# Reordering a gated feed-forward product: gate times up on GpSimd beside cube and tanh, one plus tanh last on VectorE

**Profile.** The page is one execution under the profiler, slowest core; times in us unless marked ns, Lnnn a source line. Parts: engine busy times, 40 slices in busy tenths (PEclk is TensorE's granted clock), DMA queues, the critical chain, the costliest instruction groups (busy, mean ns, idle before and its releaser), DMA issues.

```text
span 1254.3 us, 22909 instructions
## 1 busy us (share of the span) xinstructions
PE 1162.2 (93%) x8396; PEld 855.9 (68%) x8396; DVE 865.2 (69%) x2239; ACT 759.7 (61%) x1550; POOL 504.5 (40%) x469
## 2 busy tenths in 40 slices
PE   5779899899999999899999999999999999999997
PEld 4668677667776776677776776767756666666666
DVE  7867776687859667585866767487686667677623
ACT  3674366566665566566665655656666555576772
POOL 3534543434443344534443343534434243433343
PEclk8889999999999999999999999999999999999999
DMA  6105011324231043413312133402422033302001
GB/s 153 43 25 185 19 52 59 88 67 118 88 94 48 11 134 102 111 60 89 98 52 68 35 106 116 113 23 68 134 80 65 10 119 102 102 9 66 22 26 51
DMA packets 71535, 94.48 MB, mean 75 GB/s; under 512 B 9984, under 2 KB 57984, under 8 KB 71424
## 3 DMA queue, kind: packets, MB, share of 16 engines
q1 hardware_dynamic: 63760, 86.54, 23.0%
q10 hardware_dynamic: 7664, 6.49, 1.7%
HBM read 48.57 MB, written 44.04 MB: 74 GB/s over the span
## 4 chain that ended last, share of the span: by engine, by line
PE 67%; DVE 18%; DMA 6%; issue 3%; ACT 2%; POOL 2%; SPq 1%; POOLq 0%; DVEq 0%; ACTq 0%
PE bank L927 21%; PE bank L1092 10%; PE bank L1053 10%; PE bank L1002 9%; PE bank L1038 8%; DVE bank L842 4%; PE bank L982 4%; DVE MX L840 3%; DMA QF<-in_L_attn_encodings 3%; DMA QS<-qk_parts 3%; PE bank L1025 2%; DVE A L893 2%; PE bank L992 2%; DVE A L887 1%; POOL A L624 1%
## 5 line engine op out<-in xcount | busy, mean ns | idle before, releaser
L694 ACT ACTIVATE PR<-bank 128x512 f32<-128x512 f32 (+3 forms) x768 | 369.7, 492 | 349.6 <-PE bank L1038 346.4
L624 POOL TENSOR_TENSOR A<-A,U 128x512 f32<-128x512 f32 x128 | 165.6, 1293 | 352.9 <-DVE A L893 352.9
L842 DVE CUSTOM_DVE_ANT_0 bank<-bank,causal 128x128 f32<-128x128 f32 (+3 forms) x512 | 249.0, 493 | 84.4 <-PE bank L1002 81.4
L1002 PE MATMUL bank<-KS,QS 96*128 96x512 bf16 (+3 forms) x768 | 238.9, 333 | 36.8 <-DVE MX L842 15.1
L1092 PE MATMUL bank<-WD,HI 128*128 128x256 f32 x1024 | 255.6, 316 | 17.3 <-POOL LO L629 13.2
L1038 PE MATMUL bank<-QS,KS 99*128 99x512 bf16 (+3 forms) x768 | 254.4, 338 | 5.3 <-DMA QS<-MT 3.9
L927 PE MATMUL bank<-xT,WG 128*128 128x256 f32 x1536 | 250.7, 302 | 5.3 <-DVE xT L801 5.3
L927 PE MATMUL bank<-xT,WU 128*128 128x256 f32 x1536 | 249.2, 300 | 0.0
L927 PEld LDWEIGHTS bank<-xT,WG 128*128 128x128 f32 x1536 | 211.1, 192 | 29.9 <-issue 19.7
L927 PEld LDWEIGHTS bank<-xT,WU 128*128 128x128 f32 x1536 | 208.8, 191 | 19.4 <-issue 9.6
L840 DVE TENSOR_REDUCE MX<-bank 128x1 f32<-128x512 f32 x256 | 175.7, 686 | 61.8 <-PE bank L1002 60.6
(11 more groups left out here) (105 smaller groups left out, 1200.5 us busy)
## 6 DMA issues: line engine op xcount, KB each, us to landing
KS<-qk_parts SPq DMA_DIRECT2D x30, 384.0 KB, 5.8
QS<-qk_parts SPq DMA_DIRECT2D x30, 384.0 KB, 6.8
qk_parts<-PX SPq DMA_DIRECT2D x28, 384.0 KB, 2.6
head_outputs<-OD SPq DMA_DIRECT2D x32, 256.0 KB, 2.0
qk_parts<-PX SPq DMA_DIRECT2D x28, 256.0 KB, 3.0
xn_parts<-PX SPq DMA_DIRECT2D x12, 512.0 KB, 3.5
xT<-xn_parts ACTq DMA_DIRECT2D x12, 512.0 KB, 3.9
res<-in_L_attn_encodings SPq DMA_DIRECT2D x20, 256.0 KB, 3.1
```

The lines of the kernel that those rows point to most:

```text
L624: nc.gpsimd.tensor_tensor(A[:, i % 2, :], A[:, i % 2, :], U[:], ALU.mult).then_inc(product, 1)
L694: nc.scalar.activation(PR[:, t % 2, h, 0:512 - off], wbank[use % 2][:, 0:512 - off], ACT.Exp, scale=0.25).then_inc(w_free, 1)
L842: nc.vector.tensor_tensor_reduce(out=bank[:, 0:w], in0=bank[:, 0:w], in1=causal[:, 512 - w:], scale=1.0, scalar=LOWEST, op0=ALU.add, op1=A ...
L1002: last = nc.tensor.matmul(dst[:, 0:k1 - k0], QS[0:KS_ROWS, g % 2, h, qb * P:(qb + 1) * P], KS[0:KS_ROWS, g % 2, h, k0:k1], start=True, sto ...
```

**Old kernel.**

- median of 3 runs: 1255.52 us (1254.94 to 1255.72)
- the profiled execution's own time: 1256.05 us
- its span in the profile: 1254.3 us
- mean granted TensorE clock: 0.981 of full speed
- TensorE matmul busy: 1162.2 us (93%)
- VectorE busy: 865.2 us (69%)
- ScalarE busy: 759.7 us (61%)
- GpSimd busy: 504.5 us (40%)
- chain that ended last, largest shares: PE 67%, DVE 18%, DMA 6%

**Reference program.**

```python
gate = jnp.einsum('th,nh->tn', xt, Wg)
up = jnp.einsum('th,nh->tn', xt, Wu)
gelu = jnp.tanh(0.7978845608028654 * (gate + 0.044715 * gate ** 3)) * gate * 0.5 + gate * 0.5
inter = gelu * up
out = jnp.einsum('tn,hn->th', inter, Wd)
```

**Modification.** GpSimd multiplies U by G into U as soon as up is copied (piece 4) and no longer waits for VectorE. VectorE's last operation of a pair (piece 5) waits for tanh and for that product and multiplies one plus tanh by it. ScalarE's HI copy stands in piece 6 instead of 7 and waits for VectorE; the waits that guard the reuse of G and U are changed to fit.

```diff
-LAGS = (2, 3, 4, 5, 6, 7, 8, 10)
+LAGS = (2, 3, 4, 4, 5, 6, 8, 10)
...
-                        *zip(LAGS, [("square", i), ("cube", i), ("tanh", i), ("gelu", i),
-                                    ("times_up", i), ("high", i), ("low", i), ("down", i, 0)]),
+                        *zip(LAGS, [("square", i), ("cube", i), ("tanh", i), ("gate_up", i),
+                                    ("gelu", i), ("high", i), ("low", i), ("down", i, 0)]),
...
-                elif s[0] == "times_up":
+                elif s[0] == "gate_up":
                     i = s[1]
-                    pool.wait_ge(gelued, i + 1)
                     pool.wait_ge(up_copied, i + 1)
-                    nc.gpsimd.tensor_tensor(A[:, i % 2, :], A[:, i % 2, :], U[:],
-                                            ALU.mult).then_inc(product, 1)
+                    nc.gpsimd.tensor_tensor(U[:], U[:], G[:], ALU.mult).then_inc(product, 1)
...
                 elif s[0] == "square":
                     i = s[1]
                     act.wait_ge(gate_full, i + 1)
-                    wait(act, gelued, i)
+                    wait(act, cubed, i)
+                    wait(act, product, i)
                     nc.scalar.activation(G[:], gate_b[:, :], ACT.Copy)
...
                 elif s[0] == "tanh":
                     i = s[1]
                     act.wait_ge(up_full, i + 1)
-                    wait(act, product, i)
+                    wait(act, gelued, i)
                     nc.scalar.activation(U[:], up_b[:, :], ACT.Copy).then_inc(up_copied, 1)
...
                 elif s[0] == "high":
                     i = s[1]
-                    act.wait_ge(product, i + 1)
+                    act.wait_ge(gelued, i + 1)
...
                 elif s[0] == "gelu":
                     i = s[1]
                     dve.wait_ge(tanhed, i + 1)
+                    dve.wait_ge(product, i + 1)
                     a = A[:, i % 2, :]
-                    nc.vector.scalar_tensor_tensor(out=a, in0=a, scalar=1.0, in1=G[:], op0=ALU.add,
+                    nc.vector.scalar_tensor_tensor(out=a, in0=a, scalar=1.0, in1=U[:], op0=ALU.add,
                                                    op1=ALU.mult).then_inc(gelued, 1)
```

**Estimate beforehand.** The prediction took TensorE to bound the middle of the kernel and summed 1255.5 - 0.6 (chain in the last pair) - 1.5 (waits for LO) + 1 (VectorE's new idle time) = 1254.4 us, range 1247 to 1260.

**Effect.** New time over old: 1.0065, so slower.

The changed kernel takes 1264.81 us (median of 8 runs, 1261.31 to 1269.63) against 1255.62 us (1254.94 to 1259.95) for the kernel before: ratio 1.0065, 95% interval 1.0048 to 1.0083. It is slower by about 9 us. The profiled execution took 1265.64 us, its span is 1263.9 us. TensorE's busy time over the whole span is the same, 1162.0 us; what grew is the time between its instructions, from 92 to 102 us.

What follows compares the result with a forecast made beforehand.

Steps and rivals of the forecast that it cites:

- TensorE bounds the kernel, and the change counts where TensorE waits: Middle of the kernel: TensorE busy 93% of the span; the change counts only where TensorE waits for the feed-forward chain or VectorE.
- The product ends 0.65 us after tanh: Feed-forward chain: GpSimd's product, started once up is copied, runs beside tanh and normally ends some 0.65 us after it.
- The chain shortens by 0.6 us, seen in the last pair: Path from tanh to HI: shorter by about 0.6 us, not 1.28; the last down product's 3.62 us wait shrinks by that.
- One to two us back from the waits for LO, as HI moves one piece earlier: TensorE's waits for LO, 13.2 us in all: of about 9.4 us outside the end, 1 to 2 us come back.
- 17 us of new idle time on VectorE: VectorE's last operation, now also waiting for the product: at least 26 times 0.65 us, 17 us, of new idle time.
- 1 us of it reaches TensorE: TensorE's waits for VectorE's maxima, 15.1 us: with VectorE busy only 69%, 1 us of the 17 gets through.
- No price for the collision: VectorE's last operation beside GpSimd's work: the forecast sum held no term for the two engines colliding.
- the strongest way to the other side: Score banks: VectorE's new waits hold them up, a third of 17 us reaches TensorE, about 1260 us; slower by over 0.2%: 0.25.

**Why the prediction was wrong.**

The main cause: GpSimd's product now stands ahead of VectorE's last operation and ends 0.85 us after tanh in the median. VectorE waits for it (73.4 us, where it waited 31.5 us for tanh), collides with GpSimd's next operation (782 ns instead of 733), and so frees the score banks late and holds ScalarE at HI's copy. With the multiplication put behind VectorE's operation again, and the places of that operation and of HI's copy as changed, the kernel took 1248.1 us instead of 1264.8, some 5 us of which an estimate puts down to a shorter GpSimd operation in that run; up is left out of its result.

- **TensorE bounds the kernel, and the change counts where TensorE waits.** Right: its busy time is 1162 us in both, and the time between its instructions grew from 92 to 102 us. The granted clock took 3.6 us in the stretch that lost 9.2 us (0.97 instead of 0.99) and gave back 4.3 us in the start.
- **The product ends 0.65 us after tanh.** Nearly right in the median, 0.85 us.
- **The chain shortens by 0.6 us, seen in the last pair.** Mis-sized. There the way from the copied up to HI's start went from 2.73 us to 2.54 us: the product began beside the cube, took 1.63 us instead of 1.28, and TensorE's wait was 3.88 us where it had been 3.62 us.
- **One to two us back from the waits for LO, as HI moves one piece earlier.** Did not come: they went from 13.2 to 14.8 us. The earlier place of HI's copy, counted as a gain, was a cost beside the late VectorE operation: with the copy alone put back one piece the kernel took 1259.4 us, some 5 us less.
- **17 us of new idle time on VectorE.** This is the first failing step: it grew by 42 us. The sum took 0.65 us for each of the 26 times in which VectorE had waited for tanh; they cost 1.02 us each in the mean, 26.6 us, as the product itself came 1.9 to 3.5 us after tanh in three of them. It left out 20 more times in which VectorE came between the end of tanh and the end of the product, 10.1 us, and some 0.1 us from the product's end to the operation's start in all 46, 4.8 us.
- **1 us of it reaches TensorE.** The second. The share of busy time (69%) was taken as slack, but the score products wait for VectorE all the same: their waits for its maxima grew by 8.7 us (15.1 + 2.6 to 21.5 + 4.9). With the multiplication behind VectorE's operation they were 20.3 us. With the last operation and HI's copy one piece later, so that the product is mostly done, the kernel took 1250.5 us, but there they were still 24.9 us: that gain came mostly elsewhere.
- **No price for the collision.** Of 128 last operations 29 took over 0.8 us (10 before), 17 of them beside the mask on the attention weights that GpSimd starts as soon as the product ends. Taking the wait away does not help much: without it the operation ran beside the product, took 898 ns in the mean, and the kernel 1260.8 us.

With the wait removed, an operation that takes 0.69 us alone began at 328.79, in the middle of the product, and took 1.36 us, ending 0.54 us after it. The Trainium skill, SBUF — State Buffer, section "Who interferes with whom", says that a VectorE instruction with two inputs in SBUF, the on-chip memory of these tiles, contends with a GpSimd instruction that reads SBUF, and that the order of issue decides which of the two is blocked. The traces agree, with one difference in size: a VectorE operation that came second ended about 0.54 us after the GpSimd operation, sooner than its full 0.69 us.

The outcome named as the strongest way to the other side, new waits that hold up the score banks, was the right mechanism, priced at 1260 us; it came to 1264.8. That the price was so near is partly luck: it took a third of 17 us of idle time, and the runs showed 42 us, of which TensorE lost some 9 us, about a fifth. In the two profiled executions the start ran 3.9 us faster, so that the loss behind it is some 13 us; the start's gain lies in its matmuls' own time, at the higher clock, and whether it belongs to the change was not tried.

**What to carry to other kernels.**

When an operation moves from behind an engine's instruction to ahead of it, count every time that the engine arrives before the new operand's end, with the lateness that the operand really has, and not only the times it already waited; and let the instruction stand where the operand is ready: here the last operation and HI's copy one piece later turned 1264.8 us into 1250.5 us. An engine that is busy 69% had no slack where the bounding engine waits for its buffers. A step's place in the list moves an engine with idle time only if something there makes it wait: the product put two places later in the list, with no wait for VectorE, still ended 0.95 us after tanh.

**What the runs showed of the hardware.**

A VectorE operation of 0.69 us on two tiles in SBUF, the on-chip memory, that begins well before the end of a GpSimd operation is held and ends about 0.54 us behind it (after 1.56 and 1.36 us in two cases). The masked maximum, which reads a score bank and one SBUF tile, is not held: in the kernel before, its 512-column form took 698 ns in the mean when it began during a GpSimd operation and 700 ns with none beside it. GpSimd's multiplication of a tile by itself took 1056 ns, that of two tiles 1305 ns. Halving GpSimd's multiplication (1293 to 746 ns), which is no part of TensorE's work, brought 10 to 11 us in the kernel before, where VectorE does not wait for it but ScalarE does (74.6 us of waiting, 42.8 us with the half).
